# A shorter first section of tiles, an earlier second table, and a new order of loads, transposes and statistics in a fused attention and expert kernel

## The chip, the cores and the metric

The kernel runs on one core of a Trainium2 chip. The metric is the device time of one execution in microseconds. Before the change the median of three runs is 242.94 us (242.69 to 243.96).

## What is computed

```python
# x: 32 batches of 128 tokens x 128; ctx: 32 x 128 x 128; all float32
def _L0_xcond_ref(encoder_outputs, decoder_h_t, src_len, p_t, W_a, W_c):
    ...
    mask = (idx[None, :] < attn_start[:, None]) | (idx[None, :] > attn_end[:, None])
    score = jnp.einsum('nqh,hk,nlk->nql', decoder_h_t, W_a, encoder_outputs)
    score = jnp.where(mask[:, None, :], -1000000000.0, score)
    align = jax.nn.softmax(score, axis=2)
    gauss = jnp.exp(-(idx[None, :] - p_t[:, None]) ** 2 / DEV_POW)
    align = align * gauss[:, None, :]
    context = jnp.einsum('nql,nlh->nqh', align, encoder_outputs)
    cat = jnp.concatenate([context, decoder_h_t], axis=2)
    return jnp.tanh(cat @ W_c.T)

def _L0_ffn_ref(x, W_gate, W_in, b_in, W_out, b_out):      # 8 experts, 128 -> 512 -> 128
    gate_logits = jnp.einsum('bpd,de->bpe', x, W_gate)
    top_w, top_idx = jax.lax.top_k(gate_logits, K)          # K = 2
    top_w = jax.nn.softmax(top_w, axis=-1)
    combine = jnp.einsum('bpke,bpk->bpe', jax.nn.one_hot(top_idx, E, dtype=x.dtype), top_w)
    out = jnp.zeros_like(x)
    for e in range(E):
        h = jax.nn.gelu(jnp.einsum('bpd,dm->bpm', x, W_in[e]) + b_in[e], approximate=False)
        y = jnp.einsum('bpm,md->bpd', h, W_out[e]) + b_out[e]
        out = out + combine[..., e, None] * y
    return out
...
x = x + _L0_xcond_ref(ctx_1024, _layernorm(x, axis=-1), _lenS2, condB_pt, L0_xcond_W_a, L0_xcond_W_c)
x = x + _L0_ffn_ref(_layernorm(x, axis=-1), ...)
```

## The kernel before

The 32 batches go through attention in eight steps of four batches (a group each). Steps are pipelined over the engines: in step st the scores of group st are made, the outputs of group st-1, the gate of group st-2 and the keys and values of group st+1. The gated tokens are ranked in six chunks of groups (1, 1, 1, 2, 2 and 1 groups); GpSimd scatters each token's row twice, by indirect DMA, into expert order in a table in DRAM ("slots"). Then 71 tiles of 128 sorted rows follow, each through one expert (transpose, up, Gelu, down, bias); GpSimd stores each result by indirect DMA ("eout"). The tiles stand in three sections: those of the first section are loaded when the chunks 0 to CA are scattered, those of the second when the chunks to CB are, the rest at the end, and each section has a table of row numbers and experts which VectorE makes and TensorE spreads over the partitions. Last, the results are reloaded by groups and VectorE adds them to x with the gate's weights, partly during the last tiles. With CA = 2 the first section covers 12 batches and has T1 = 17 tiles, with CA = 1 it covers 8 batches and has T1 = 9 (`sure`); the second section ends at tile T2 = 33 in both.

Of the kernel before, what the change touches and what calls it, by code (L numbers as in the profile page):

```python
# [14 lines left out]
P = 128  # L15
# [17 lines left out]

CHUNKS = ((0, 1), (1, 2), (2, 3), (3, 5), (5, 7), (7, 8))
NC = len(CHUNKS)
CA, CB, CC = 2, 3, 4
GA, GF, GC = CHUNKS[CA][1], CHUNKS[CB][1], CHUNKS[CC][1]


# [23 lines left out]
def build(nc, x, ctx_in, pt, lens, w_a, w_c, w_gate, w_in, b_in, w_out, b_out, out):  # L63
# [3 lines left out]
    with ExitStack() as es:  # L67
# [145 lines left out]
        def _(sp):  # L213
# [31 lines left out]
            sp.dma_start(lenc[:, :], lens.rearrange("(b o) -> b o", o=1)).then_inc(s_win, 16)  # L245
            load_x(1)
            load_ctx(1)
            sp.wait_ge(s_g, 1)
            sp.dma_start(gauss_d, gauss[:, :]).then_inc(s_wst, 16)
            load_x(2)  # L250
            load_x(3)
            sp.dma_start(wg[:, :], w_gate).then_inc(s_wg, 16)
            sp.dma_start(bin_r[:, :], b_in.rearrange("e (c m) -> (e c) m", m=P)).then_inc(s_bin, 16)
            sp.wait_ge(s_wst, 16)
            load_window(0)
            load_window(1)
            load_ctx(2)
            load_x(4)
            load_x(5)
            load_ctx(3)  # L260
            load_x(6)
# [64 lines left out]
            for t in range(T2, T):  # L326
# [2 lines left out]
                if EARLY <= t < EARLY + GF:  # L329
                    load_y(t - EARLY)  # L330
                load_tile(t)
            sp.wait_ge(s_f, 3)
            store_out(0, 3)
            wait_stores(T3)
            for g in range(GF, GC):
                load_y(g)
            sp.wait_ge(s_f, GF)
            store_out(3, GF)
            wait_stores(T)
# [11 lines left out]
        def _(pool):  # L351
# [71 lines left out]
            mask_rows(1)  # L423
            rstd1(2, 3)
            mask_rows(2)
            rstd1(3, 5)
            mask_rows(3)
            mask_rows(4)
            rstd1(5, 7)
            rstd2(0)  # L430
            mask_rows(5)
            rstd1(7, 8)
            mask_rows(6)
            mask_rows(7)
            rstd2(1)
            scatter(0, 0, 4)
# [2 lines left out]
            scatter(1, 0, 2)  # L439
            rstd2(3)  # L440
            scatter(1, 2, 8)
            rstd2(4)
            scatter(2, 0, 6)
            rstd2(5)
            scatter(2, 6, 8)
            scatter(3, 0, 4)
            rstd2(6)
            scatter(3, 4, 12)
            rstd2(7)
            scatter(3, 12, 16)  # L450
            scatter(4, 0, 16)
# [5 lines left out]
        def _(act):  # L457
# [42 lines left out]
            def step(st):  # L500
                g1, g2, gf, gn = st - 1, st - 2, st + 1, st + 2
                ok1, ok2, okf, okn = g1 >= 0, g2 >= 0, gf < NG, gn < NG
                if ok1:
                    evac(alT[:, :, :], p_alT[:, :], "Tal", "alc", g1)
                if okf:
                    evac(encT[:, :, :], p_encT[:, :], "Tenc", "encc", gf)
                exps(st)
                if ok1:
                    tanhs(g1)
                if ok2:  # L510
                    token_copy(g2)
                if okf:
                    evac(xnT[:, gf % 2], p_xnT[:, :], "Txn", "xnc", gf)
                if ok2:
                    logit_copy(g2)
                if okf:
                    evac(Gs[:, :, :], p_G[:, :], "G", "Gc", gf)
                if okn:
                    norm1(gn, 0, 1)
                if okf:  # L520
                    evac(Vs[:, gf % 2], p_V[:, :], "V", "Vc", gf)
                if okn:
                    norm1(gn, 1, GB)
# [35 lines left out]
            for t in range(T):  # L559
                gelus(t)  # L560
                if t + 2 < T:
                    copy_x(t + 2)
                if t == 0:
                    evac(alT[:, :, :], p_alT[:, :], "Tal", "alc", NG - 1)
                elif t == 1:
                    tanhs(NG - 1)
                    token_copy(NG - 2)
                    logit_copy(NG - 2)
                elif t == 8:
                    token_copy(NG - 1)  # L570
                elif t == 10:
                    logit_copy(NG - 1)
                elif t == 24:
                    act.wait_ge(s_md, NC)
                    sc.activation(th[:, :], md[:, :], ACT.Tanh, scale=-0.5).then_inc(s_th, 1)

        @block.vector
        def _(dve):
# [40 lines left out]

            def stats2(g):  # L620
                dve.wait_ge(q["x1"], g + 1)
                stats(g, st2, mv2[:, g % 2], ve2[:, g % 2], q["st2"], q["mv2"], q["ve2"], table=g == 4)

            def shift1(g):
                dve.wait_ge(q["rs1"], g + 1)
# [15 lines left out]
            def step(st):  # L641
                a, g1, g2, gn = st % 2, st - 1, st - 2, st + 2
                dve.wait_ge(q["S"], st + 1)
                v.tensor_reduce(nmax[:, a, :], p_S[:, :].rearrange("p (b l) -> p b l", b=GB), AX, ALU.max,
                                negate=True).then_inc(q["nmx"], 1)
                if st < 3:
                    stats1(2 * st + 3)
                if st in RANKS:
                    place(RANKS[st])
                if g2 >= 0:  # L650
                    norm2(g2)
                if st < 2:
                    stats1(2 * st + 4)
                if st == 6:
                    spread(0, T1, 1)
                dve.wait_ge(q["exp"], st + 1)
                v.reciprocal(rinv[:, a, :], ssum[:, a, :]).then_inc(q["rinv"], 1)
                if gn < NG:
                    shift1(gn)
                wait(dve, q["Tal"], st)  # L660
                dve.wait_ge(s_winb[a], 16 * (st // 2 + 1))
                dve.wait_ge(q["rinv"], st + 1)
                for b in range(GB):
                    if st == 5:
                        plan_a(b)
                    ins = v.scalar_tensor_tensor(al[:, b, :], ex[:, b, :], rinv[:, a, b:b + 1], gs[:, a, b, :],  # L666
                                                 ALU.mult, ALU.mult)
                ins.then_inc(q["al"], 1)
                if g1 >= 0:
                    add_x1(g1)  # L670
                    stats2(g1)
                if st == 5:
                    table_op(1, 9)
                    pick(3, 0, GB)
                    find(3, 0, GB)
                elif st + 1 in RANKS:
                    c = RANKS[st + 1]
                    b0 = GB if c == 3 else 0
                    pick(c, b0)
                    find(c, b0)  # L680
                    mark(c)
                if st == 7:
                    pick(4, 0, GB)
                    find(4, 0, GB)
                if st == 7:
                    plan_b()
                    dve.wait_ge(s_wi, 16 * WPC)
                    copy_wi(0)
                    copy_wi(1)
# [184 lines left out]
            for u in range(T + 3):  # L874
# [5 lines left out]
                    copy_wi(u + 2)  # L880
                if u < T:
                    find_rows(u)
                if u == 1:
                    add_x1(NG - 1)
                    stats2(NG - 1)
                elif u == 2:
                    pick(4, GB)
                    find(4, GB)
                elif u == 3:
                    mark(4)  # L890
                elif u == 5:
                    place(4)
                elif u == 6:
                    norm2(NG - 1)
                elif u == 7:
                    for i in range(5):
                        table_op(2, i)
                elif u == 8:
                    for i in range(5, 10):
                        table_op(2, i)  # L900
                elif u == 9:
                    plan_c()
                elif u == 11:
                    spread(T1, T2, 2)
                elif u == 12:
                    pick(5)
                    find(5)
# [16 lines left out]
                    v.tensor_scalar(wt[:, 0, :], th[:, :], 0.5, 0.5, ALU.mult, ALU.add).then_inc(s_wt, 1)  # L924
                    v.tensor_scalar(wt[:, 1, :], th[:, :], -0.5, 0.5, ALU.mult, ALU.add).then_inc(s_wt, 1)
                elif u >= 60:
                    for _ in range(2 if u < 66 else 3):
                        combine(done)
                        done += 1
            while done < GC * GB * K:  # L930
                combine(done)
                done += 1
# [10 lines left out]
        def _(pe):  # L943
# [109 lines left out]
            def step(st):  # L1053
# [4 lines left out]
                    value_product(0)  # L1058
                if st in RANKS:
                    rank(RANKS[st])  # L1060
                if st == 6:
                    spread(0, T1, 1)
                if ok1:
                    weights(g1)
# [2 lines left out]
                if st == 1:  # L1067
                    pe.wait_ge(s_bin, 16)
                    tr(p_binT[:, 0:E * MC], bin_r[:, :], ident[0:E * MC, 0:E * MC]).then_inc(s_bT, 1)
                if ok1:  # L1070
                    outputs(g1)
                if ok2:
                    gate_tokens(g2)
                if okf:
                    tokens(gf)
                if ok2:
                    gate(g2)
                if okf:
                    key_product(gf)
                    value_product(gf)  # L1080

            context(0)
# [34 lines left out]
            pe.wait_ge(s_wo, 16 * WPC)  # L1117
            pe.wait_ge(q["exp"], NG)
            pe.wait_ge(q["Vc"], NG)
            warm_up(24, bank[2])  # L1120
            x_transpose(0)
            x_transpose(1)
            for u in range(T + 2):
                if u < T:
                    up(u)
# [2 lines left out]
                if u == 0:  # L1128
                    weights(NG - 1)
                elif u == 1:  # L1130
                    outputs(NG - 1)
                    gate_tokens(NG - 2)
                    gate(NG - 2)
                elif u == 3:
                    pe.wait_ge(q["alc"], NG)
                    pe.wait_ge(q["x1"], NG)
# [3 lines left out]
                    gate_tokens(NG - 1)  # L1140
                elif u == 10:
                    gate(NG - 1)
                    spread(T1, T2, 2)
                elif u == 15:
                    rank(5)
                elif u == 22:
# [24 lines left out]
```

## Time and profile before

| what | before |
|---|---|
| time of the profiled execution | 243.72 us |
| its span | 242.0 us |
| busy: TensorE, VectorE, ScalarE, GpSimd | 88%, 67%, 63%, 66% of the span |
| scatters by GpSimd (L410) | 64, mean 983 ns each |
| stores of results by GpSimd (L417) | 71, mean 993 ns each; a median of 2.4 us to landing |
| load of one tile (xin) | a median of 1.9 us to landing |
| TensorE busy, 20 to 30, 40 to 50 and 120 to 160 us | 9.27 of 10, 9.44 of 10 and 40.00 of 40 us |

The busy share is an average over parts with different limits: the attention steps end at about 80 us, the tiles follow, and the tail without TensorE begins at about 226 us. The chain of waits names at each moment the work that ended last; a wait for several events is put down to the last one.

### The profile page before, as it was taken

Reading aid. Unit: us, or ns where it says so; the run is one execution under the profiler, and the core shown is the slowest. Engines: PE = TensorE matmul, PEld = TensorE weight load, DVE = VectorE, ACT = ScalarE, POOL = GpSimd, SP = SyncE. Lnnn points to the kernel's source line nnn. Section 1 sums busy time; section 2 is a strip of 40 time slices with the busy share of each in tenths; the row PEclk is TensorE's granted clock in tenths of the full one; section 3 lists DMA queues with packets and bytes.
Section 4 is the critical chain, followed back from the end, with each engine's and each line's share of the span. In section 5 each row is a group of like instructions: output and inputs, shape, how many; then the busy total and the mean of one; then the engine's idle time right before and its main releaser. Section 6 shows DMA issues by size and latency. Waiting matters only on the chain.

```text
span 242.0 us, 7325 instructions
## 1 busy us (share of the span) xinstructions
PE 213.3 (88%) x1771; PEld 199.7 (83%) x1771; DVE 161.5 (67%) x733; ACT 152.3 (63%) x524; POOL 160.5 (66%) x188
## 2 busy tenths in 40 slices
PE   6786998999998789999999999999999999999700
PEld 5465777778786678999999999999999999999600
DVE  2759798887978848784677545454454545779883
ACT  2867777779675464665767676667776677766300
POOL 6535554878678878577747777777777777744620
PEclk9997999999999999999999999999999999999975
DMA  5685458389611463211542424433223328900857
GB/s 159 172 225 161 137 154 257 135 234 253 166 65 37 101 132 83 68 51 56 130 108 74 145 81 114 114 98 88 85 89 83 95 71 245 343 26 23 225 183 214
DMA packets 36968, 31.94 MB, mean 132 GB/s; under 512 B 4593, under 2 KB 31539, under 8 KB 36928
## 3 DMA queue, kind: packets, MB, share of 16 engines
q1 hardware_dynamic: 32608, 22.95, 35.2%
q0 software_dynamic: 4320, 8.53, 10.2%
q8 instruction: 16, 0.26, 0.5%
q14 instruction: 24, 0.20, 0.3%
HBM read 20.22 MB, written 11.70 MB: 132 GB/s over the span
## 4 chain that ended last, share of the span: by engine, by line
PE 74%; DVE 10%; DMA 5%; ACT 5%; issue 2%; SPq 2%; POOL 1%; DVEq 1%; POOLq 0%; ACTq 0%
PE bank L1100 26%; PE bank L1112 25%; PE bank L1006 3%; PE bank L1093 3%; DMA xs<-in_x 3%; PE bank L1027 3%; PE bank L1007 2%; PE bank L993 2%; PE bank L959 2%; DVE al L666 2%; PE bank L974 2%; PE bank L979 2%; DMA eout<-ys,dst 2%; ACT alT L468 1%; DVE st L602 1%
## 5 line engine op out<-in xcount | busy, mean ns | idle before, releaser
L552 ACT ACTIVATE hid<-bank,binT 128x128 f32<-128x128 f32 x284 | 81.2, 368 | 45.8 <-PE bank L1100 45.7
L417 POOL DMA_INDIRECT eout<-ys,dst x71 | 70.5, 993 | 27.0 <-issue 13.5
L410 POOL DMA_INDIRECT slots<-rows,slot x64 | 62.9, 983 | 24.9 <-issue 17.1
L1100 PE MATMUL bank<-xT,wi_t 128*128 128x128 f32 x568 | 75.2, 275 | 1.1 <-DVE wi_t L826 1.1
L1112 PE MATMUL bank<-wo,hid 128*128 x568 | 75.3, 276 | 0.4 <-DVE ys L841 0.4
L1100 PEld LDWEIGHTS bank<-xT,wi_t 128*128 128x128 f32 x568 | 69.1, 192 | 1.2 <-ACT xT L542 1.2
L1112 PEld LDWEIGHTS bank<-wo,hid 128*128 128x128 f32 x568 | 68.9, 192 | 0.8 <-issue 0.8
L826 DVE COPY wi_t<-wi 128x512 f32 x71 | 32.1, 453 | 20.1 <-issue 15.6
L841 DVE TENSOR_TENSOR ys<-bank,boutb 128x128 f32<-128x128 f32 x71 | 20.7, 291 | 32.8 <-PE bank L1112 29.5
L542 ACT ACTIVATE xT<-bank 128x128 f32<-128x128 f32 x71 | 20.8, 293 | 1.6 <-PE bank L1093 1.6
L1093 PE MATMUL bank<-ident,xin 128*128 128x128 f32 x71 | 19.4, 273 | 0.6 <-ACT xT L542 0.6
L853 DVE SCALAR_TENSOR_TENSOR xs<-yb,wt,xs 128x128 f32<-128x128 f32 x64 | 18.1, 344 | 2.7 <-DMA yb<-eout 2.7
L848 DVE TENSOR_SCALAR dst<-xin,eidf 128x1 uint32<-128x1 f32 x71 | 18.8, 264 | 0.0
L602 DVE BATCH_NORM_STATS2 st<-xs 128x6 f32<-128x128 f32 x64 | 14.1, 279 | 6.9 <-DMA xs<-in_x 6.6
L475 ACT ACTIVATE xn<-xs,nb,rs 128x128 f32<-128x128 f32 x32 | 13.7, 482 | 3.2 <-DVE nb L626 3.2
L1006 PE MATMUL bank<-wcT,xnT 128*128 128x128 f32 x64 | 13.7, 298 | 2.0 <-ACT alT L468 1.9
L387 POOL TENSOR_TENSOR rs<-ve,mhalf 128x4 f32<-128x4 f32 (+1 forms) x6 | 7.4, 1227 | 10.1 <-DVE ve L614 10.1
L1006 PEld LDWEIGHTS bank<-wcT,xnT 128*128 128x128 f32 x64 | 10.1, 199 | 3.7 <-ACT alT L468 3.7
L392 POOL TENSOR_TENSOR rs<-ve,mhalf 128x4 f32<-128x4 f32 x8 | 8.5, 1059 | 6.8 <-DVE ve L614 6.5
L1007 PE MATMUL bank<-Vs,alT 128*128 128x128 f32 x64 | 12.7, 282 | 0.0
L1027 PEld LDWEIGHTS bank<-wg,xmT 128*128 128x128 f32 x64 | 7.7, 191 | 4.6 <-ACT xmT L468 4.6
L666 DVE SCALAR_TENSOR_TENSOR al<-ex,rinv,gs 128x128 f32<-128x128 f32 x32 | 10.9, 391 | 0.7
(139 smaller groups left out, 272.1 us busy)
## 6 DMA issues: line engine op xcount, KB each, us to landing
xin<-slots SPq DMA_DIRECT2D x71, 66.0 KB, 1.9
yb<-eout SPq DMA_DIRECT2D x7, 512.0 KB, 5.9
xs<-in_x SPq DMA_DIRECT2D x8, 256.0 KB, 3.1
enc<-in_ctx SPq DMA_DIRECT2D x8, 256.0 KB, 4.1
gs<-gauss_d SPq DMA_DIRECT2D x8, 256.0 KB, 4.8
wi<-in_w_in SPq DMA_DIRECT2D x4, 512.0 KB, 6.0
wo<-in_w_out SPq DMA_DIRECT2D x4, 512.0 KB, 7.2
eout<-ys,dst POOLq DMA_INDIRECT x71, 2.4
```

Of the source, the lines that this page charges most:

```text
L410: g.indirect_dma_start(slots, bass.IndirectOffsetOnAxis(ap=slot[:, n, j:j + 1], axis=0), rows[:, n, :], None).then_inc(s_scat[c], 16)
L417: g.indirect_dma_start(eout, bass.IndirectOffsetOnAxis(ap=dst[a][:, :], axis=0), ys[a][:, :], None, bounds_check=NROWS - 1, oob_is_err=Fal ...
L542: sc.activation(xT[t % 2][:, :], p_xT(t), ACT.Copy).then_inc(t_xc, 1)
L552: ins = sc.activation(hid[t % 3][:, c, :], p_H[t % 2][:, c * P:(c + 1) * P], ACT.Gelu, bias=binT[:, bass.ds(ev * MC + c, 1)])
L826: v.tensor_copy(wi_t[t % 3][:, :], wi[:, bass.ds(ev * M, M)]).then_inc(t_wi, 1)
L841: v.tensor_tensor(ys[t % UY][:, :], p_Y(t), boutb[:, bass.ds(ev * P, P)], ALU.add).then_inc(t_y, 1)
L848: v.tensor_scalar(dst[a][:, :], xi[:, SECOND:SECOND + 1], eidf[:, t:t + 1], xi[:, TOKEN:TOKEN + 1], ALU.is_equal, ALU.add).then_inc(t_dst, 1)
L853: return v.scalar_tensor_tensor(xs[:, n, :], yb[:, g, K * b + j, :], wt[:, j, n:n + 1], xs[:, n, :], ALU.mult, ALU.add)
L1006: mm(o, xnT[:, g % 2, b, :], wcT[:, 1, :], start=True, stop=False)
L1093: tr(p_xT(t), xin[t % UN][:, 0:P], ident[:, :]).then_inc(t_xT, 1)
L1100: ins = mm(p_H[t % 2][:, c * P:(c + 1) * P], wi_t[t % 3][:, c * P:(c + 1) * P], xT[t % 2][:, :], start=True, stop=True)
L1112: ins = mm(p_Y(t), hid[t % 3][:, c, :], wo[:, bass.ds(ev * M + c * P, P)], start=c == 0, stop=c == MC - 1)
```

## The change

CA goes from 2 to 1. The second table is computed at tile 0 (it was at tiles 7 and 8) and spread at tiles 2 and 3 (at 10 and 11); VectorE's picking for chunk 4 and `plan_b` move from step 7 to tile 0. The first table moves one step ahead. TensorE makes the token transposes ahead of the outputs and the key product ahead of the gate; ScalarE copies the keys ahead of the logits. VectorE's statistics of groups 3 to 6 move behind the attention weights of steps 0 and 1. Loads of x and of the windows change places, and the last reloads (`load_y` of groups 5 and 6) are issued ahead of the first output store. The warm-up transposes ahead of the tiles go from 24 to 12, with 4 more behind the first two tile transposes. More combinations are made per tile from tile 61 on.

```diff
@@ -33,7 +33,7 @@
 
 CHUNKS = ((0, 1), (1, 2), (2, 3), (3, 5), (5, 7), (7, 8))
 NC = len(CHUNKS)
-CA, CB, CC = 2, 3, 4
+CA, CB, CC = 1, 3, 4
 GA, GF, GC = CHUNKS[CA][1], CHUNKS[CB][1], CHUNKS[CC][1]
 
 
@@ -245,17 +245,17 @@
             sp.dma_start(lenc[:, :], lens.rearrange("(b o) -> b o", o=1)).then_inc(s_win, 16)
             load_x(1)
             load_ctx(1)
+            load_x(2)
             sp.wait_ge(s_g, 1)
             sp.dma_start(gauss_d, gauss[:, :]).then_inc(s_wst, 16)
-            load_x(2)
             load_x(3)
-            sp.dma_start(wg[:, :], w_gate).then_inc(s_wg, 16)
-            sp.dma_start(bin_r[:, :], b_in.rearrange("e (c m) -> (e c) m", m=P)).then_inc(s_bin, 16)
             sp.wait_ge(s_wst, 16)
             load_window(0)
+            sp.dma_start(bin_r[:, :], b_in.rearrange("e (c m) -> (e c) m", m=P)).then_inc(s_bin, 16)
+            sp.dma_start(wg[:, :], w_gate).then_inc(s_wg, 16)
+            load_x(4)
+            load_ctx(2)
             load_window(1)
-            load_ctx(2)
-            load_x(4)
             load_x(5)
             load_ctx(3)
             load_x(6)
@@ -329,11 +329,11 @@
                 if EARLY <= t < EARLY + GF:
                     load_y(t - EARLY)
                 load_tile(t)
-            sp.wait_ge(s_f, 3)
-            store_out(0, 3)
             wait_stores(T3)
             for g in range(GF, GC):
                 load_y(g)
+            sp.wait_ge(s_f, 3)
+            store_out(0, 3)
             sp.wait_ge(s_f, GF)
             store_out(3, GF)
             wait_stores(T)
@@ -423,14 +423,14 @@
             mask_rows(1)
             rstd1(2, 3)
             mask_rows(2)
+            mask_rows(3)
             rstd1(3, 5)
-            mask_rows(3)
             mask_rows(4)
+            mask_rows(5)
+            rstd2(0)
             rstd1(5, 7)
-            rstd2(0)
-            mask_rows(5)
+            mask_rows(6)
             rstd1(7, 8)
-            mask_rows(6)
             mask_rows(7)
             rstd2(1)
             scatter(0, 0, 4)
@@ -439,13 +439,14 @@
             scatter(1, 0, 2)
             rstd2(3)
             scatter(1, 2, 8)
+            scatter(2, 0, 1)
             rstd2(4)
-            scatter(2, 0, 6)
+            scatter(2, 1, 7)
             rstd2(5)
-            scatter(2, 6, 8)
-            scatter(3, 0, 4)
+            scatter(2, 7, 8)
+            scatter(3, 0, 5)
             rstd2(6)
-            scatter(3, 4, 12)
+            scatter(3, 5, 12)
             rstd2(7)
             scatter(3, 12, 16)
             scatter(4, 0, 16)
@@ -511,10 +512,10 @@
                     token_copy(g2)
                 if okf:
                     evac(xnT[:, gf % 2], p_xnT[:, :], "Txn", "xnc", gf)
+                if okf:
+                    evac(Gs[:, :, :], p_G[:, :], "G", "Gc", gf)
                 if ok2:
                     logit_copy(g2)
-                if okf:
-                    evac(Gs[:, :, :], p_G[:, :], "G", "Gc", gf)
                 if okn:
                     norm1(gn, 0, 1)
                 if okf:
@@ -563,8 +564,8 @@
                 if t == 0:
                     evac(alT[:, :, :], p_alT[:, :], "Tal", "alc", NG - 1)
                 elif t == 1:
+                    token_copy(NG - 2)
                     tanhs(NG - 1)
-                    token_copy(NG - 2)
                     logit_copy(NG - 2)
                 elif t == 8:
                     token_copy(NG - 1)
@@ -619,7 +620,7 @@
 
             def stats2(g):
                 dve.wait_ge(q["x1"], g + 1)
-                stats(g, st2, mv2[:, g % 2], ve2[:, g % 2], q["st2"], q["mv2"], q["ve2"], table=g == 4)
+                stats(g, st2, mv2[:, g % 2], ve2[:, g % 2], q["st2"], q["mv2"], q["ve2"], table=g == 3)
 
             def shift1(g):
                 dve.wait_ge(q["rs1"], g + 1)
@@ -643,15 +644,13 @@
                 dve.wait_ge(q["S"], st + 1)
                 v.tensor_reduce(nmax[:, a, :], p_S[:, :].rearrange("p (b l) -> p b l", b=GB), AX, ALU.max,
                                 negate=True).then_inc(q["nmx"], 1)
-                if st < 3:
-                    stats1(2 * st + 3)
+                if st == 2:
+                    stats1(NG - 1)
                 if st in RANKS:
                     place(RANKS[st])
                 if g2 >= 0:
                     norm2(g2)
-                if st < 2:
-                    stats1(2 * st + 4)
-                if st == 6:
+                if st == 5:
                     spread(0, T1, 1)
                 dve.wait_ge(q["exp"], st + 1)
                 v.reciprocal(rinv[:, a, :], ssum[:, a, :]).then_inc(q["rinv"], 1)
@@ -661,16 +660,23 @@
                 dve.wait_ge(s_winb[a], 16 * (st // 2 + 1))
                 dve.wait_ge(q["rinv"], st + 1)
                 for b in range(GB):
-                    if st == 5:
+                    if st == 4:
                         plan_a(b)
                     ins = v.scalar_tensor_tensor(al[:, b, :], ex[:, b, :], rinv[:, a, b:b + 1], gs[:, a, b, :],
                                                  ALU.mult, ALU.mult)
                 ins.then_inc(q["al"], 1)
+                if st == 0:
+                    stats1(3)
+                    stats1(4)
                 if g1 >= 0:
                     add_x1(g1)
                     stats2(g1)
+                if st == 1:
+                    stats1(5)
+                    stats1(6)
+                if st == 4:
+                    table_op(1, 9)
                 if st == 5:
-                    table_op(1, 9)
                     pick(3, 0, GB)
                     find(3, 0, GB)
                 elif st + 1 in RANKS:
@@ -680,10 +686,6 @@
                     find(c, b0)
                     mark(c)
                 if st == 7:
-                    pick(4, 0, GB)
-                    find(4, 0, GB)
-                if st == 7:
-                    plan_b()
                     dve.wait_ge(s_wi, 16 * WPC)
                     copy_wi(0)
                     copy_wi(1)
@@ -880,28 +882,27 @@
                     copy_wi(u + 2)
                 if u < T:
                     find_rows(u)
-                if u == 1:
+                if u == 0:
+                    pick(4, 0, GB)
+                    find(4, 0, GB)
+                    plan_b()
+                    for i in range(10):
+                        table_op(2, i)
+                elif u == 1:
                     add_x1(NG - 1)
                     stats2(NG - 1)
                 elif u == 2:
                     pick(4, GB)
                     find(4, GB)
                 elif u == 3:
+                    spread(T1, T2, 2)
                     mark(4)
                 elif u == 5:
                     place(4)
                 elif u == 6:
                     norm2(NG - 1)
-                elif u == 7:
-                    for i in range(5):
-                        table_op(2, i)
-                elif u == 8:
-                    for i in range(5, 10):
-                        table_op(2, i)
                 elif u == 9:
                     plan_c()
-                elif u == 11:
-                    spread(T1, T2, 2)
                 elif u == 12:
                     pick(5)
                     find(5)
@@ -924,9 +925,10 @@
                     v.tensor_scalar(wt[:, 0, :], th[:, :], 0.5, 0.5, ALU.mult, ALU.add).then_inc(s_wt, 1)
                     v.tensor_scalar(wt[:, 1, :], th[:, :], -0.5, 0.5, ALU.mult, ALU.add).then_inc(s_wt, 1)
                 elif u >= 60:
-                    for _ in range(2 if u < 66 else 3):
-                        combine(done)
-                        done += 1
+                    for _ in range(2 if u == 60 else 3):
+                        if done < GF * GB * K:
+                            combine(done)
+                            done += 1
             while done < GC * GB * K:
                 combine(done)
                 done += 1
@@ -1058,7 +1060,7 @@
                     value_product(0)
                 if st in RANKS:
                     rank(RANKS[st])
-                if st == 6:
+                if st == 5:
                     spread(0, T1, 1)
                 if ok1:
                     weights(g1)
@@ -1067,16 +1069,17 @@
                 if st == 1:
                     pe.wait_ge(s_bin, 16)
                     tr(p_binT[:, 0:E * MC], bin_r[:, :], ident[0:E * MC, 0:E * MC]).then_inc(s_bT, 1)
+                if okf:
+                    tokens(gf)
                 if ok1:
                     outputs(g1)
                 if ok2:
                     gate_tokens(g2)
                 if okf:
-                    tokens(gf)
+                    key_product(gf)
                 if ok2:
                     gate(g2)
                 if okf:
-                    key_product(gf)
                     value_product(gf)
 
             context(0)
@@ -1117,9 +1120,11 @@
             pe.wait_ge(s_wo, 16 * WPC)
             pe.wait_ge(q["exp"], NG)
             pe.wait_ge(q["Vc"], NG)
-            warm_up(24, bank[2])
+            pe.wait_ge(q["x1"], NG - 1)
+            warm_up(12, bank[2])
             x_transpose(0)
             x_transpose(1)
+            warm_up(4, bank[6])
             for u in range(T + 2):
                 if u < T:
                     up(u)
@@ -1128,9 +1133,11 @@
                 if u == 0:
                     weights(NG - 1)
                 elif u == 1:
+                    gate_tokens(NG - 2)
                     outputs(NG - 1)
-                    gate_tokens(NG - 2)
                     gate(NG - 2)
+                elif u == 2:
+                    spread(T1, T2, 2)
                 elif u == 3:
                     pe.wait_ge(q["alc"], NG)
                     pe.wait_ge(q["x1"], NG)
@@ -1140,7 +1147,6 @@
                     gate_tokens(NG - 1)
                 elif u == 10:
                     gate(NG - 1)
-                    spread(T1, T2, 2)
                 elif u == 15:
                     rank(5)
                 elif u == 22:
```

## Rows read from the trace of the kernel before

**Rows 1.** The chain of waits: start in us, length in us, what.
```profile
11.06 6.40 DMA xs<-in_x
...
107.00 0.89 PE bank L1100 x8
...
230.14 4.08 DMA eout<-ys,dst
```

**Rows 2.** TensorE's waits: total us, times, longest us.
```profile
PE bank L1027 <- ACT xmT L468: 2.9, 7, 0.7
...
PE bank L1006 <- ACT alT L468: 1.9, 6, 0.7
```

**Rows 3.** The timeline around the first tiles: start us, us, engine, line, operation.
```profile
80.53 0.36 DVE L709 MAX8 top<-logits 128x8 f32<-128x8 f32 x4
...
83.78 0.97 DVE L826 COPY wi_t<-wi 128x512 f32 x2 [0.75 <-DVE first L772]
...
98.46 0.96 POOL L410 DMA_INDIRECT slots<-rows,slot  x1 [0.30 <-issue]
```

## The prediction

> Until about 95 us the kernel is a chain of attention steps in which TensorE hands small waits to ScalarE and VectorE; from there to 226 us TensorE is busy without a gap, and a tail of stores and reloads closes the span. TensorE's work does not change, so what counts is how early the tiles start, whether they are fed, and the tail.
>
> The chain waits 6.40 us for a load of x that VectorE's statistics need ahead of the first attention weights [rows 1]. With that load issued sooner and the later statistics placed behind the weights, I expect 2 to 3 us of it back. In the steps TensorE waits 2.9 us for the token copy and 1.9 us for the weights copy [rows 2]; with the transposes and the key product put into these gaps, about 3 us. At the change to tiles, VectorE's picking and planning fills 80.53 to 83.78 us ahead of the first weight copy, for which TensorE waits [rows 3]; moved behind tile 0, it gives about 2.5 us. That is 8 us in all, but not all of it arrives: tile 9 now needs the scatters of the fourth chunk, and the last of these leaves GpSimd at 98.46 us, one behind the other with no room to hurry [rows 3]. If they begin 3.5 us earlier, they end near 96; 2.4 us to land and 1.9 us to load make about 100.5, and tile 9's product, which ran at 107.00 us [rows 1], starts at 101 to 102 at best. So 5 us reach the tiles.
>
> In the tail the last store of a tile's result took 4.08 us [rows 1] against a median of 2.4 us, beside the large reload and output store. With the reloads no longer behind the output store, about 2 us come back. The sum is 7 us.
>
> The strongest way to the other side: the starved tile 9, the second table's VectorE work in the first tiles and combinations that reach for results not yet reloaded stall TensorE for longer than the start gains, and the time is 245 us.
>
> I predict 236.0 us, range 232.5 to 240.5; chances 0.85 faster, 0.06 within 0.5%, 0.09 slower.

## The result: 250.3 us, and the profile after

The changed kernel takes 250.34 us (median of four runs, 248.95 to 251.6), the kernel before beside it 242.81 us; the ratio is 1.0312 with a 95% interval of 1.0233 to 1.0392. The profiled execution has a span of 248.7 us, 6.7 us more than before. Some executions of the kernels below are about 2% longer than the shortest of the same kernel: ratios leave these out and medians hold them, and the traces of the first three experiments and of the one with the second table alone are of such longer executions.

The work is the same; it stands later. Starts in us of the score maxima (`nmax`, one per attention step), of tiles' first products and of the last result store, from the timelines; the third column is a run of the section on experiments:

| | before | changed | statistics and sections back |
|---|---|---|---|
| maximum of step 1 | 20.42 | 19.63 | 17.47 |
| step 2 | 28.99 | 29.24 | 24.60 |
| step 3 | 38.68 | 41.80 | 34.35 |
| step 4 | 47.66 | 50.11 | 42.75 |
| step 5 | 56.49 | 59.87 | 51.17 |
| step 6 | 65.42 | 71.12 | 60.26 |
| step 7 | 74.39 | 79.31 | 68.51 |
| tile 0 | 84.57 | 87.64 | 78.48 |
| tile 5 | 98.62 | 104.08 | 93.67 |
| tile 9 | 106.83 | 112.29 | 101.88 |
| last result store | 230.14 | 235.15 | 225.18 |
| span | 242.0 | 248.7 | 238.7 |

The lag arises in three places, between steps 2 and 3 (2.9 us), between steps 4 and 6 (3.2 us) and between tiles 3 and 4 (2.8 us); steps between them are shorter than before (step 3 to 4 8.31 us against 8.98). Measured against the third column, the changed kernel is 4.6 us late at step 2, 7.5 at step 3, 10.9 at step 6 and 10.0 at the end. From tile 5 on the lag stays at 5.0 to 5.5 us, and the tail adds 1.7.

TensorE's waits, changed kernel (total us, times, longest):

```profile
PE bank L961 <- DVE rows L633: 5.2, 1, 5.2
PE bank L1115 <- DVE ys L843: 3.2, 1, 3.2
PE bank L1039 <- DVE cnt L728: 2.3, 3, 1.7
...
PE bank L1049 <- DVE base L738: 1.0, 1, 1.0
PE bank L1029 <- ACT xmT L469: 0.7, 1, 0.7
...
PE bank L1008 <- ACT alT L469: 0.7, 1, 0.7
```

The two waits of [rows 2] have gone from 2.9 and 1.9 to 0.7 us each. In their place stand waits for VectorE: 5.2 us for the normalized rows of group 0, 3.2 us for the bias of tile 0, 1.7 and 1.0 us for chunk 2. No wait for a tile's load (`xin`) is in the list.

The chain of waits, changed kernel (start, length, what), and the timeline rows that answer to [rows 3]:

```profile
112.45 0.89 PE bank L1103 x8
...
235.15 5.27 DMA eout<-ys,dst
```

```profile
86.24 0.43 DVE L828 COPY wi_t<-wi 128x512 f32 x1 [0.40 <-issue]
...
89.93 0.36 DVE L711 MAX8 top<-logits 128x8 f32<-128x8 f32 x4
...
103.16 1.21 POOL L410 DMA_INDIRECT slots<-rows,slot  x1 [0.31 <-issue]
```

Against [rows 1] the load of x has left the chain, tile 9 is 5.45 us later and the last store takes 5.27 us instead of 4.08. The picking now stands behind the first weight copy, as intended.

VectorE's timeline in steps 0 to 2, changed kernel (start, length, line, operation, idle before and for what):

```profile
15.44 0.18 DVE L656 RECIPROCAL rinv<-ssum 128x4 f32<-128x4 f32 x1 [2.07 <-ACT ex L485]
...
21.89 0.18 DVE L656 RECIPROCAL rinv<-ssum 128x4 f32<-128x4 f32 x1 [1.57 <-ACT ex L485]
...
26.47 0.86 DVE L603 BATCH_NORM_STATS2 st<-xs 128x6 f32<-128x128 f32 x4
...
27.86 0.86 DVE L603 BATCH_NORM_STATS2 st<-xs 128x6 f32<-128x128 f32 x4
...
29.24 0.68 DVE L645 TENSOR_REDUCE nmax<-bank 128x4 f32<-128x512 f32 x1
...
32.05 1.10 DVE L633 TENSOR_SCALAR rows<-xs,mv,rs 128x128 f32<-128x128 f32 x4
```

VectorE idles 2.07 and 1.57 us waiting for the exponentials, the places where two groups' statistics each stood before. The statistics of groups 5 and 6 are now made at 26.47 and 27.86 us, ahead of step 2's maximum, whose scores TensorE had finished at 24.6 us. The rows of group 0 come behind that maximum, at 32.05 us, and TensorE stands still for them.

What the wait does to TensorE, by windows (us, busy of PE, PEld, DVE, ACT, POOL, granted clock, DMA share, GB/s), changed kernel:

```profile
28.00:33.00 5.00, 0.02 (x1) 0.00 (x0) 4.86 (x23) 1.99 (x9) 3.42 (x3) 0.80 0.79 240
33.00:36.00 3.00, 2.79 (x8) 1.73 (x8) 2.88 (x9) 1.08 (x2) 1.25 (x2) 0.50 0.00 0
36.00:42.00 6.00, 6.00 (x34) 5.33 (x33) 3.04 (x26) 2.92 (x7) 1.01 (x1) 0.56 0.73 219
...
60.00:66.00 6.00, 5.02 (x32) 5.04 (x32) 3.23 (x16) 2.59 (x10) 4.47 (x6) 0.72 0.52 170
```

The same windows of the kernel before:

```profile
33.00:36.00 3.00, 2.75 (x19) 2.04 (x18) 2.96 (x8) 1.58 (x4) 1.25 (x2) 1.00 0.06 19
36.00:42.00 6.00, 5.02 (x43) 4.24 (x42) 4.94 (x35) 4.67 (x16) 2.34 (x3) 1.00 0.85 252
...
60.00:66.00 6.00, 5.70 (x43) 4.63 (x42) 5.90 (x41) 4.16 (x10) 3.90 (x5) 1.00 0.61 148
```

Behind the still stretch TensorE is granted 0.50 and 0.56 of full speed until 42 us; the kernel before has 1.00 from 28 to 42 us. From 60 to 66 us there is a second drop, to 0.72. TensorE's timeline just ahead of that one:

```profile
59.73 0.19 PE L1039 MATMUL bank<-cnt,tri 128*128 128x40 bf16 x1 [1.66 <-DVE cnt L728]
...
60.99 0.36 PE L1049 MATMUL bank<-ident,tid 128*128 128x9 f32 x2 [0.98 <-DVE base L738]
```

In step 5 TensorE ranks chunk 2 (L1039) and now also spreads the first table (L1049). VectorE made the table's operations in step 4, between those of its statistics, so chunk 2's marks come late; and the spread waits until chunk 2 is placed. Before, the spread stood in step 6, which ranks nothing. With the shorter first section the table no longer needs chunk 2, which is what let it move ahead.

### The profile page after: what moved, and what is told of

Same layout as the page of the kernel before. It is cut to its first block, busy times and chain, and to the rows that moved or that the text cites. A ratio compares the mean times of both kernels' runs of the same rounds, so it can differ in the third digit from the quotient of the medians.

```text
span 248.7 us, 7309 instructions
## 1 busy us (share of the span) xinstructions
PE 214.7 (86%) x1763; PEld 201.4 (81%) x1763; DVE 162.4 (65%) x733; ACT 151.5 (61%) x524; POOL 163.0 (66%) x188
## 4 chain that ended last, share of the span: by engine, by line
PE 61%; DVE 20%; ACT 5%; DMA 4%; POOL 4%; issue 3%; SPq 1%; DVEq 0%; POOLq 0%
PE bank L1115 25%; PE bank L1103 24%; DVE st L603 3%; PE bank L1096 3%; ACT ex L485 3%; DVE al L665 2%; PE bank L961 2%; DMA eout<-ys,dst 2%; POOL slots L410 2%; DVE mv L609 2%; PE bank L1029 1%; DVE which L718 1%; DVE xs L855 1%; DVE xs L639 1%; PE bank L981 1%
## 5 line engine op out<-in xcount | busy, mean ns | idle before, releaser
L417 POOL DMA_INDIRECT eout<-ys,dst x71 | 73.5, 1035 | 26.9 <-issue 13.2
L828 DVE COPY wi_t<-wi 128x512 f32 x71 | 31.4, 443 | 19.9 <-issue 17.0
L485 ACT ACTIVATE ex<-bank,nmax 128x128 f32<-128x128 f32 x32 | 11.3, 372 | 4.6 <-DVE nmax L645 4.6
L1029 PEld LDWEIGHTS bank<-wg,xmT 128*128 128x128 f32 x64 | 8.7, 209 | 4.9 <-ACT xmT L469 4.3
L665 DVE SCALAR_TENSOR_TENSOR al<-ex,rinv,gs 128x128 f32<-128x128 f32 x32 | 10.9, 394 | 0.5
```

The costliest lines, as they stand in the source:

```text
L417: g.indirect_dma_start(eout, bass.IndirectOffsetOnAxis(ap=dst[a][:, :], axis=0), ys[a][:, :], None, bounds_check=NROWS - 1, oob_is_err=Fal ...
L828: v.tensor_copy(wi_t[t % 3][:, :], wi[:, bass.ds(ev * M, M)]).then_inc(t_wi, 1)
```

## The experiments

**The statistics alone put back.**

```diff
-                if st == 2:
-                    stats1(NG - 1)
+                if st < 3:
+                    stats1(2 * st + 3)
...
+                if st < 2:
+                    stats1(2 * st + 4)
...
-                if st == 0:
-                    stats1(3)
-                    stats1(4)
...
-                if st == 1:
-                    stats1(5)
-                    stats1(6)
```

> The changed kernel (250.3 us) with VectorE's statistics of groups 3 to 6 back where they were (ahead of the attention weights of steps 0 and 1); all else as changed. In the trace of the changed kernel the third step's maximum came at 29.24 us against 28.99 before, the fourth at 41.80 against 38.68: 2.9 us lost in one step, in which TensorE waited 5.2 us for the normalized rows of group 0 and then ran at half clock. Theory A (the statistics of groups 5 and 6, put ahead of the next step's maximum and of the rows, make that wait): the wait and most of the half clock go, fourth maximum near 39, time near 247.5. Rival (the tiles are fed too late by GpSimd's scatters with a first section of 9 tiles, so that what is won earlier is lost at tile 9): the fourth maximum comes earlier, the time stays within 1 us, 249.5 or more.

Median 247.09 us (seven executions, 244.91 to 250.24), ratio to the kernel before 1.0121 (1.0073 to 1.0169), near what theory A expects. TensorE's longest wait for the rows falls from 5.2 to 0.7 us, step 3's maximum comes at 37.49 us. The largest single share, but the kernel is still slower than before: from the maximum of step 5 to that of step 6 it takes 12.4 us (55.65 to 68.09), longer than the changed kernel's 11.25.

**The first section and its table alone put back.**

```diff
-CA, CB, CC = 1, 3, 4
+CA, CB, CC = 2, 3, 4
...
-                if st == 5:
+                if st == 6:
                     spread(0, T1, 1)
...
-                    if st == 4:
+                    if st == 5:
                         plan_a(b)
```

> The changed kernel with the first section back at 12 batches and the first table back at steps 5 and 6; the second table stays at tiles 0 to 3, the statistics as changed. From the fifth to the seventh maximum the changed kernel took 21.0 us against 17.8 before: 3.2 us more, with TensorE waits of 1.7 us for the marks of chunk 2 and 1.0 us for its placing, and a second stretch at half clock. Theory B (the table falls into the step that ranks chunk 2, and both are on VectorE's chain): 3 us come back, time near 247.3, no clock drop between 60 and 66 us. Rival (the new order of transposes and key product makes the steps longer): the fifth to the seventh maximum still take about 21 us and the time stays near 250.

Median 249.3 us (four executions, 245.32 to 249.6). From the maximum of step 4 to that of step 6 it takes 17.5 us (50.04 to 67.55), as theory B has it, and the new order of TensorE is cleared of the longer steps. But by the median only 1 us reaches the end: TensorE waits 3.4 us for the bias of tile 0 and runs tile 4's product at half clock (1.91 us).

**Sections and both tables put back**, that is, the run above and the second table at tiles 7, 8 and 11 with the picking and plan in step 7:

```diff
-                if u == 0:
-                    pick(4, 0, GB)
-                    find(4, 0, GB)
-                    plan_b()
-                    for i in range(10):
-                        table_op(2, i)
...
+                elif u == 11:
+                    spread(T1, T2, 2)
```

> As the run before, and the second table back at tiles 7, 8 and 11, with the picking for chunk 4 and its plan back in step 7: sections and tables as before the change, the rest as changed. The product of tile 4 came at 101.67 us in the changed kernel against 96.39 before, of which 2.8 us arose between tiles 3 and 4, where TensorE waited 3.2 us for VectorE's bias of tile 0, which stood behind the table's operations. Theory C (that table in VectorE's queue delays the first tiles): against the run with the first table alone put back, the gap between tiles 3 and 4 shrinks by 2.8 us, but the picking and plan come back ahead of the first weight copy, which costs about 1.5 us of it: time near 246. Rival (the wait for the bias was only slack of the late scatters): no gain, 247 or more.

Median 249.2 us (four executions, 245.58 to 249.37), ratio 1.021 (1.0125 to 1.0295). The expected 246 is missed: the gap between tiles 3 and 4 shrinks from 5.8 to 4.05 us, but TensorE now waits 1.6 us for the first weight copy and makes tile 0's product at half clock (2.05 us).

**Statistics, sections and tables put back** (both edits together).

> Statistics, sections and tables all as before the change; left are the order of loads, the transposes and key product moved on TensorE with the copies on ScalarE, the warm-up of 12 and 4, and the moves in the tail. If theories A, B and C are all of the loss, this is at or under the time before: the steps without a wait took 8.3 us against 8.98 in the changed kernel's trace, and the tail lost 1.7 us, so 240 to 242. If the loss sits in what is left (the order of loads, the warm-up, the tail), it stays over 244.

Median 240.59 us, ratio 0.9894 (0.9845 to 0.9943): faster than the kernel before. What is left of the change, loads, TensorE's order, warm-up and tail, is a gain of about 1% together; the whole loss is in what this run undoes. Singly the two parts gave 3.3 and 1.1 us by the medians, together 9.8; by the ratios about 4.6 and 2.5, together 10.2. VectorE's timeline of this run:

```profile
14.54 0.86 DVE L603 BATCH_NORM_STATS2 st<-xs 128x6 f32<-128x128 f32 x4
...
15.93 0.17 DVE L658 RECIPROCAL rinv<-ssum 128x4 f32<-128x4 f32 x1
...
24.60 0.68 DVE L645 TENSOR_REDUCE nmax<-bank 128x4 f32<-128x512 f32 x1
```

The statistics of groups 3 and 4 fill the wait for the exponentials, which is gone ahead of the reciprocal (L658). It now starts 3.5 us behind the maximum, against 2.8 in the changed kernel, so of some 2.8 us of statistics about 0.7 delays it. And step 2's maximum is 4.6 us earlier than in the changed kernel.

**The first wait filled with dummy transposes**, on the changed kernel.

```diff
+                if st == 2:
+                    pe.wait_ge(s_bTc, 1)
+                    warm_up(40, bank[7])
                 if ok2:
                     gate_tokens(g2)
```

> The changed kernel (250.3 us) with 40 dummy transposes (0.11 us each, about 4.6 us) on TensorE in the third step, just ahead of its wait of 5.2 us for the normalized rows of group 0; nothing is taken away and the wait still ends when VectorE is done, near 33.2 us. If the half clock after the wait is the loss of that step, the clock stays full and the fourth maximum, at 41.80 us in the changed kernel, comes near 38.5, as before the change (38.68); the time falls to about 247. If the wait itself is the loss (VectorE's order of work, whatever the clock), the fourth maximum stays at 41 or later and the time at 250.

Median 251.79 us, ratio 1.0373 (1.0296 to 1.045). TensorE's timeline and windows of this run:

```profile
27.44 4.53 PE L950 MATMUL bank<-ident 128*128 128x128 f32 x40
32.80 0.66 PE L961 MATMUL bank<-ident,rows 128*128 128x128 f32 x4 [0.83 <-DVE rows L633]
```

```profile
33.00:42.00 9.00, 8.19 (x67) 6.95 (x66) 7.89 (x41) 6.42 (x20) 3.33 (x4) 1.00 0.57 170
...
60.00:66.00 6.00, 6.00 (x33) 5.29 (x32) 2.22 (x8) 3.91 (x14) 3.92 (x4) 0.68 0.25 75
```

The rows come hardly earlier (32.80 us against 33.20), but the clock stays at 1.00 and step 3's maximum comes at 38.54 us: the loss from step 2 to step 3 was the half clock, as expected. The time did not follow. The step from 5 to 6 now takes 12.5 us (56.71 to 69.20), tile 4's product runs at half clock (1.91 us), and tile 5 starts at 104.78 us, no earlier than in the changed kernel. The gain is lost again in the later stalls.

**The second table alone left early** (statistics and first table put back).

> The changed kernel with the statistics back and the first section of 12 batches and its table at steps 5 and 6 back, but the second table still computed at tile 0 and spread at tiles 2 and 3: the run that has everything back is at 240.6 us, so what this one takes above it is the price of the second table's place. If TensorE's wait of 3.2 us for the bias of tile 0 is a cost of its own, tile 4's product comes near 8 us behind tile 2's (in the run with everything back it comes 5.9 us behind), perhaps at half clock, and the time is 242.5 to 245. If the statistics and the first table were all of the loss, and the wait for the bias only showed because the clock and the scatters were late, the time is within 0.6 us of 240.6.

Median 241.39 us, ratio 0.9869 (0.9827 to 0.9911), against 0.9894 with the second table back too: no price of its own is shown. Theory C falls as a separate cause; the step expectation was half right (9.4 us from tile 2 to tile 4 in the trace, 83.83 to 93.24, but tile 2 is 1.7 us earlier).

**The tail alone, on the kernel before.**

```diff
-            sp.wait_ge(s_f, 3)
-            store_out(0, 3)
             wait_stores(T3)
             for g in range(GF, GC):
                 load_y(g)
+            sp.wait_ge(s_f, 3)
+            store_out(0, 3)
...
-                    for _ in range(2 if u < 66 else 3):
+                    for _ in range(2 if u == 60 else 3):
```

> The kernel before (243.0 us) with only the change's tail: the last reloads ahead of the first output store, and three combinations per tile from tile 61 on. From the end of TensorE's work to the end of the span the changed kernel took about 1.7 us longer than the kernel before, and so did the run with statistics and sections put back (238.7 us span, last result store landed 5.9 us after its issue): the second output store is issued 0.9 us ahead of the last result store instead of 0.4 us behind it. If this order is the cause, the tail alone is 1.5 us slower than the kernel before, 244.5. If the tail's lengthening only followed from the late front, it is within 0.5 us of 243 or faster, as the blind sum had it (2 us faster).

Median 244.91 us against 243.18, ratio 1.0047 (1.0009 to 1.0085). From the last result store to the end it takes 13.5 us (229.90 to 243.4) against 11.9 before. The timeline of this run:

```profile
228.40 4.80 DVE L853 SCALAR_TENSOR_TENSOR xs<-yb,wt,xs 128x128 f32<-128x128 f32 x18
228.57 1.02 POOL L417 DMA_INDIRECT eout<-ys,dst  x1 [0.30 <-DVE ys L841]
229.90 4.16 POOL L417 DMA_INDIRECT eout<-ys,dst  x1 [0.30 <-issue]
```

and that of the kernel before:

```profile
228.64 1.92 DVE L853 SCALAR_TENSOR_TENSOR xs<-yb,wt,xs 128x128 f32<-128x128 f32 x7
...
230.14 1.27 POOL L417 DMA_INDIRECT eout<-ys,dst  x1 [0.30 <-issue]
...
231.29 4.29 DVE L853 SCALAR_TENSOR_TENSOR xs<-yb,wt,xs 128x128 f32<-128x128 f32 x16 [0.73 <-DMA yb<-eout]
```

The slower tail is shown, and its cause looks different from what was expected: GpSimd's own instruction for the last store spans 4.16 us, beside VectorE's 18 combinations without a gap. It ends at 234.06 us, 0.86 us behind the last of them.

**The tail with a pause of VectorE, and the tail with the output store last**, one execution each, both on the tail alone:

```diff
+            dve.wait_ge(s_yst[(T - 1) % UY], stored(T, (T - 1) % UY))
             while done < GC * GB * K:
```

> The run with the tail alone (244.9 us), and VectorE pauses after the last tile until the last result store has landed; only then it makes the combinations of groups 5 and 6, which it otherwise starts at once. In the run with the tail alone GpSimd's instruction for the last result store spans 4.16 us, from 229.90 to 234.06 us, while VectorE runs 18 combinations without a gap from 228.40 to 233.20; in the kernel before it spans 1.27 us, and VectorE has a gap of 0.73 us there. If VectorE's unbroken run holds GpSimd's instruction up, it falls to about 1.3 us here and the chain's piece for the store from 5.26 to 2.5 to 3.5 us. If the output store issued ahead of it is the cause, both stay.

```diff
+            wait_stores(T)
             sp.wait_ge(s_f, GF)
             store_out(3, GF)
-            wait_stores(T)
```

> The run with the tail alone (244.9 us), with the second output store (groups 3 and 4) issued behind the landing of the last result store instead of ahead of it; VectorE as in that run. If the output store ahead of it holds the last result store up, as the expectation of the run with the tail alone had it, GpSimd's instruction falls from 4.16 to about 1.3 us and the chain's piece from 5.26 to 3 us or less. If VectorE's unbroken run of combinations is the cause, both stay near 4.16 and 5.26 us.

The timelines of the run with the pause and of the run with the output store last:

```profile
230.10 0.98 POOL L417 DMA_INDIRECT eout<-ys,dst  x1 [0.30 <-issue]
233.00 6.39 DVE L853 SCALAR_TENSOR_TENSOR xs<-yb,wt,xs 128x128 f32<-128x128 f32 x24 [3.80 <-DMA eout<-ys,dst]
```

```profile
227.77 4.80 DVE L853 SCALAR_TENSOR_TENSOR xs<-yb,wt,xs 128x128 f32<-128x128 f32 x18
...
229.27 4.16 POOL L417 DMA_INDIRECT eout<-ys,dst  x1 [0.30 <-issue]
```

With the pause the instruction takes 0.98 us and the store 2.88 us in the chain; from the last result store to the end it takes 11.8 us, against 11.9 in the kernel before (the run took 243.60 us beside 245.09 for that kernel). With the output store moved, both stay (4.16 and 5.27 us; 246.28 us), and the instruction again ends 0.86 us behind the last combination. So VectorE's unbroken run holds the last store up. Why it does not hold up the store ahead of it, which takes 1.02 us beside the first combinations of the same run (228.57 us), stays open.

## Why the prediction was wrong

It forecast 236 us, 7 us faster; the kernel became 7.5 us slower.

- **The main cause.** Two moves give TensorE new waits for VectorE, each followed by half clock. The statistics of groups 3 to 6 were taken out of VectorE's waits for the exponentials (where it now idles 2.07 and 1.57 us) and put behind the attention weights; those of groups 5 and 6 thus hold up the maximum of step 2 and the rows of group 0, for which TensorE waits 5.2 us, and then it runs at 0.50 to 0.56 of its clock until 42 us. And the first table, moved one step ahead with the shorter first section, falls into the step that ranks chunk 2: waits of 1.7 and 1.0 us and a granted clock of 0.72 from 60 to 66 us. With both undone and the rest of the change kept, the kernel took 241.4 us instead of 250.3, a ratio to the kernel before of 0.9869 (0.9827 to 0.9911). Beside the trace of the kernel with the second table put back too (240.6 us), the changed kernel is 4.6 us late at the maximum of step 2, 7.5 at that of step 3, 10.9 at that of step 6, and 10.0 at the end: the whole loss stands by step 6.

- **The step that failed: "with the later statistics placed behind the weights" was booked as part of a gain of 2 to 3 us.** It asked what the statistics delay where they stood, and not what they delay where they go: there they put the maximum of step 2 at 29.24 us, against 24.60 with statistics and sections put back. The early load gives the gain without them: with both put back, the maximum of step 1 came at 17.47 us, against 20.42 before and 19.63 changed. In their old place the statistics fall for the most part into VectorE's wait for the exponentials: of some 2.8 us in each of the first two steps only 0.7 and 1.4 delay the reciprocal behind it.

- **The half clock was not in the sum at all.** The Trainium skill, page "TensorE: Matmul & The Clock Gate" (Part 1, "What's actually happening"), says that the default state is throttled and that activity releases the throttle; this trace agrees with its granted 0.50 behind 5 us without work. That the clock, and not TensorE's standing still, is the loss from step 2 to step 3 was shown by 40 dummy transposes in the wait: at full clock step 3's maximum came at 38.54 us instead of 41.80, though TensorE could take up the rows only 0.4 us earlier. The time was 251.8 us all the same. The gain was lost again behind step 3: the step from 5 to 6 went from 11.25 to 12.5 us, and tile 4's product ran at half clock.

- **The losses may not simply add.** By the medians, the statistics alone put back won 3.3 us (247.1), sections and tables alone 1.1 us (249.2), and both 9.8 us (240.6). By the ratios to the kernel before it is about 4.6 and 2.5 us singly and 10.2 together, and the intervals of these ratios do not rule out a plain sum. That a gain in one place can be lost in later stalls is shown by the dummy transposes. How much each of the later stalls takes was not settled.

- **The steps: right.** Waits of 2.9 and 1.9 us were to be filled by transposes and key product, for about 3 us. The waits fell to 0.7 us each, and steps without a new stall take 8.2 to 8.3 us instead of 9.0. With statistics and sections put back, the way from the maximum of step 1 to that of step 7 took 51.0 us instead of 54.0. In that run 5 us did reach the tiles, as forecast (tile 5 at 93.67 us instead of 98.62), by the load and the steps alone.

- **The change to tiles: 2.5 us forecast, none kept.** VectorE's picking and planning, moved behind tile 0, was to free TensorE's first tiles. Tile 0 does start earlier, 8.33 us behind the last maximum instead of 10.18. But by tile 5 it is 24.77 us against 24.23: picking, planning and the table's operations, now behind tile 0's first product, stand ahead of its bias, for which TensorE waits 3.2 us. Taken back when the other stalls were gone, they made no difference clear of noise (medians of 240.6 against 241.4 us, ratios to the kernel before of 0.9894 against 0.9869), so the move is neither a gain nor the main cause.

- **The starved tile 9: not seen, and not put to the test.** The forecast let 5 of 8 us reach the tiles because tile 9 would wait for the scatters of the fourth chunk. The last scatter of the fourth chunk begins at 103.16 us, tile 9's product runs at 112.29, and TensorE's waits list none for a tile's load; from tile 5 to tile 9 it takes 8.21 us, as before. But the tiles came 5 us late here; whether tile 9 would starve with early tiles and the short first section, no run shows. The first part of the forecast's way to the slower side (245 us) rested on it too; the kernel became slower by another way.

- **The tail: 2 us faster forecast, 1.7 us slower measured.** The last store was thought to be slow because of the reload and output store beside it. With only the tail's moves the kernel before went from 243.2 to 244.9 us (ratio 1.0047, 1.0009 to 1.0085). The reloads now land so early that VectorE runs 18 combinations without a gap, and GpSimd's instruction for the last store spans 4.16 us beside them; before, VectorE had a gap of 0.73 us there and the instruction took 1.27. With VectorE paused until that store landed, it took 0.98 us, and the tail from that store to the end took 11.8 us, against 13.5 without the pause and 11.9 before; with the output store moved out of the way instead, the instruction took 4.16 again. The Trainium skill, page "SBUF — State Buffer" ("Who interferes with whom"), says that a VectorE instruction with two SBUF inputs contends with a GpSimd instruction that reads SBUF; a combination reads two SBUF tiles, and the 4.16 against 0.98 us agree with it. The store just ahead, which took 1.02 us beside the same unbroken run, does not, and what sets the two stores apart is open.

## What to carry to other kernels

Before work is moved off a path, look at what the engine does in the place it leaves: if it would idle there (here 2.07 and 1.57 us for the exponentials), so much of the work was free, and in its new place all of it may delay something. Before two jobs share a step, look whether both end in a wait of the same engine. And price a new wait of TensorE with the slow stretch behind it, read from the granted clock by windows; a stall that is filled alone may give nothing while others stand behind it (251.8 us with the wait filled, 250.3 without).

## What had not been expected of the hardware

- TensorE's wait of 5.2 us cost another 2.9 us behind it: at a granted clock of 0.50 to 0.56 the way to the next maximum took from 33.2 to 41.8 us, where it took from 32.8 to 38.5 with the clock held at 1.00 by dummy transposes.
- GpSimd's last indirect store took 4.16 us instead of 0.98 while VectorE ran 18 combinations of two SBUF tiles without a gap, and ended 0.86 us behind them; with a gap of 0.73 us in VectorE's work it took 1.27 us. The store ahead of it took 1.02 us beside the same combinations, so not every store is held up.
